# Mamba scan layer: C, B and step-size rows as two time halves on two partition halves; B's diagonal blocks shared evenly by GpSimd and ScalarE

## The edit

The product that makes the rows of C, B and step size (`c_dt_rows`) writes two time halves of 256 steps onto partitions 0 to 63 and 64 to 127, where it wrote 104 partitions by 512 steps. One ScalarE instruction copies both halves, and its bias sets the row of ones that the step size's product needs; three instructions and a memset did this before. The products that read the rows, and the store of C, are split by time half. Of the diagonal blocks, GpSimd now builds half, in two instructions a chunk, and ScalarE the other half, in 32 short instructions: eight after unit 11, eight after unit 12 and 16 after unit 15.

```diff
-        w_cd = sb("w_cd", [P, 2, 104])
+        w_cd = sb("w_cd", [P, 2, 64])
         w_dt = sb("w_dt", [105, 2, P])
+        one_row = sb("one_row", [P, 1])
...
-        rows = over(76, 1)
-        rows_b = over(77, 1)
+        rows = over(76, 1)[:, 0:L // 2]
...
-                sp.dma_start(c_d[par], rows[0:NS, :]).then_inc(s_cd, 16)
+                for th in range(2):
+                    sp.dma_start(c_d[par, :, th * L // 2:(th + 1) * L // 2], rows[64 * th:64 * th + NS, :]).then_inc(s_cd, 16)
...
             def c_dt_rows(t, i):
                 pe.wait_ge(s_u, 2 * t + 2)
                 for h in range(2):
-                    m = mm(pp[0:104, 0, :], w_cd[:, h, :], u[t % 3][:, h, :], start=h == 0, stop=h == 1)
+                    for th in range(2):
+                        m = mm(pp[64 * th:64 * th + 64, 0, 0:L // 2], w_cd[:, h, :], u[t % 3][:, h, th * L // 2:(th + 1) * L // 2],
+                               start=h == 0, stop=h == 1)
                 m.then_inc(s_xd, 1)
 
             def b_columns(t, ahead):
@@ -498,16 +501,20 @@
                 if ahead:
                     pe.wait_ge(s_lv, t + 2)
                 for c in range(4):
-                    m = mm(pp[:, 1, 0:4 * NS].rearrange("p (g c k) -> p c g k", g=2, c=4)[:, c, :, :], rows_b[32:48, P * c:P * c + P], idn[32:48, 32:48],
-                           start=True, stop=True)
+                    for th in range(2):
+                        k = 64 * th
+                        m = mm(pp[k:k + 64, 1, 0:4 * NS].rearrange("p (g c k) -> p c g k", g=2, c=4)[:, c, :, :],
+                               rows[k:k + 32, :].rearrange("p (s c) -> p c s", c=4)[:, c, :], idn[k:k + 32, k + NS:k + 2 * NS],
+                               start=True, stop=True)
                 m.then_inc(s_bt, 1)
 
             def step_size(t):
                 pe.wait_ge(s_rows, t + 1)
                 pe.wait_ge(s_btc, t + 1)
                 for h in range(2):
-                    k = 64 + 32 * h
-                    m = mm(pp[:, h, :], w_dt[k:k + 9, h, :], rows[k:k + 9, :], start=True, stop=True)
+                    for th in range(2):
+                        k = 32 + 64 * th
+                        m = mm(pp[:, th, h * L // 2:(h + 1) * L // 2], w_dt[k:k + 9, h, :], rows[k:k + 9, :], start=True, stop=True)
...
                 if m in (0, 4):
                     pe.wait_ge(s_dg, 2 * t + gp + 1)
-                if m == 4:
-                    pe.wait_ge(s_dga, t + 1)
+                    pe.wait_ge(s_dga, 2 * t + gp + 1)
...
-                A(rows[0:72, :], pp[0:72, 0, :], ACT.Copy)
-                A(rows_b[32:48, :].rearrange("p (c s) -> p c s", c=4), pp[32:48, 0, :].rearrange("p (s c) -> p c s", c=4), ACT.Copy)
-                A(rows[96:104, :], pp[96:104, 0, :], ACT.Copy).then_inc(s_rows, 1)
+                A(rows, pp[:, 0, 0:L // 2], ACT.Identity, bias=one_row[:, :]).then_inc(s_rows, 1)
...
-                A(delta, pp, ACT.Softplus).then_inc(s_del, 1)
+                A(delta.rearrange("p h (t l) -> p t h l", t=2), pp.rearrange("p t (h l) -> p t h l", h=2), ACT.Softplus).then_inc(s_del, 1)
...
-            def diagonals(t):
+            def diagonals(t, gp, c):
                 act.wait_ge(s_btc, t + 1)
-                act.wait_ge(s_set, UNITS * t)
-                for c in range(2, 4):
-                    for j in range(4):
-                        for gi in range(2):
-                            d = A(diag[1][:, c, j, :].rearrange("p (s g) -> p g s", g=2)[:, gi, :], dmask[:, :], ACT.Copy,
-                                  scale=b_t[:, 1, c, 2 * j + gi:2 * j + gi + 1])
-                d.then_inc(s_dga, 1)
+                act.wait_ge(s_set, UNITS * (t - 1) + 12 + 4 * gp)
+                for j in range(4):
+                    for gi in range(2):
+                        d = A(diag[gp][:, c, j, :].rearrange("p (s g) -> p g s", g=2)[:, gi, :], dmask[:, :], ACT.Copy,
+                              scale=b_t[:, gp, c, 2 * j + gi:2 * j + gi + 1])
+                if c == 3:
+                    d.then_inc(s_dga, 1)
...
                     if m == 10 and real(i + 1):
                         copy_du(t + 1, i + 1)
+                    if m in (11, 12) and real(i + 1):
+                        diagonals(t + 1, 0, m - 9)
                     if m == 15 and real(i + 1):
-                        diagonals(t + 1)
+                        for c in (2, 3):
+                            diagonals(t + 1, 1, c)
...
-            def diagonals(t, gp, part):
-                if part == 0:
-                    pool.wait_ge(s_btc, t + 1)
-                    pool.wait_ge(s_set, UNITS * (t - 1) + 12 + 4 * gp)
-                dst = diag[gp][:, 2 * part:2 * part + 2, :, :].rearrange("p c j (s g) -> p (c j) s g", g=2)
+            def diagonals(t, gp):
+                pool.wait_ge(s_btc, t + 1)
+                pool.wait_ge(s_set, UNITS * (t - 1) + 12 + 4 * gp)
+                dst = diag[gp][:, 0:2, :, :].rearrange("p c j (s g) -> p (c j) s g", g=2)
                 one = dmask[:, :].rearrange("p (k s g) -> p k s g", k=1, g=1).to_broadcast([P, 8, 64, 2])
-                col = b_t[:, gp, 2 * part:2 * part + 2, :].rearrange("p c (j s g) -> p (c j) s g", s=1, g=2).to_broadcast([P, 8, 64, 2])
-                d = nc.gpsimd.tensor_tensor(dst, one, col, ALU.mult)
-                if part == 1 or gp == 1:
-                    d.then_inc(s_dg, 1)
+                col = b_t[:, gp, 0:2, :].rearrange("p c (j s g) -> p (c j) s g", s=1, g=2).to_broadcast([P, 8, 64, 2])
+                nc.gpsimd.tensor_tensor(dst, one, col, ALU.mult).then_inc(s_dg, 1)
 
             def layer0(i):
                 t = i + 1
@@ -1083,19 +1090,16 @@
                     if m == 8 and real(i + 1):
                         step_u(t + 1, i + 1)
                     if m == 11 and real(i + 1):
-                        diagonals(t + 1, 0, 0)
-                    if m == 12 and real(i + 1):
-                        diagonals(t + 1, 0, 1)
+                        diagonals(t + 1, 0)
                     if m == 15 and real(i + 1):
-                        diagonals(t + 1, 1, 0)
+                        diagonals(t + 1, 1)
...
-                V.memset(rows[64:P, :], 1.0).then_inc(s_dve0, 1)
-                dve.wait_ge(s_dve0, 17)
...
-    cd_t = np.zeros((2 * P, 104), f)
+    cd_t = np.zeros((2 * P, 64), f)
     cd_t[:, 0:NS] = xp_t[:, DTR + NS:]
-    cd_t[:, 64:72] = cd_t[:, 96:104] = xp_t[:, 0:DTR]
-    cd_t[:, 32:48] = xp_t[:, DTR:DTR + NS].reshape(2 * P, 2, 2, 4).transpose(0, 1, 3, 2).reshape(2 * P, NS)
+    cd_t[:, 32:32 + DTR] = xp_t[:, 0:DTR]
+    cd_t[:, NS:2 * NS] = xp_t[:, DTR:DTR + NS].reshape(2 * P, 2, 2, 4).transpose(0, 1, 3, 2).reshape(2 * P, NS)
...
+    one_at = np.zeros((P, 1), f)
+    one_at[[32 + DTR, 96 + DTR]] = 1
```

More of the change, by code:

```diff
@@ L37, in mamba_sdf_kernel @@
                      d_skip, w_out_t, sw1_t, sb1, sw2_t, sb2, sw3, sb3, mw1_t, mw1_pt, mb1, mw2_bd, mw2_rt, mb2,
-                     mw3_bd, mb3, mw4_bd, mb4, center, group_mean, ones_mean, ident, select, diagonal, pad_mask,
+                     mw3_bd, mb3, mw4_bd, mb4, center, group_mean, ones_mean, ident, select, diagonal, pad_mask, one_at,
                      points, same_group, out):
@@ L206, in mamba_sdf_kernel @@
         act_counts = {s_sq: 1, s_lv: 1, s_rs: 1, s_c3: 1, s_sz: 2, s_u: 2, s_rows: 1, s_btc: 1,
-                      s_del: 1, s_dut: 1, s_dga: 1, s_dA: 2 * UNITS, s_car: UNITS // 2, s_f1l: 2, s_f2l: 1,
+                      s_del: 1, s_dut: 1, s_dga: 2, s_dA: 2 * UNITS, s_car: UNITS // 2, s_f1l: 2, s_f2l: 1,
                       s_t2: 2 * NG, s_t3: NG, s_sg: 1}
@@ L218, in mamba_sdf_kernel @@
             (w_x, w_in_t[:, 0:2 * P]), (w_z[:], w_in_t[:, 2 * P:4 * P]), (tapw, conv_w_t.partition_broadcast(P)), (cb[:], conv_b), (lnw[:], ln_w), (lnb[:], ln_b),
-            (w_cd[:], w_cd_t), (w_dt[64:73], w_dt_t), (w_dt[96:105], w_dt_t), (a_neg[:], a_log), (dsk[:], d_skip),
+            (w_cd[:], w_cd_t), (w_dt[32:41], w_dt_t), (w_dt[96:105], w_dt_t), (one_row[:], one_at), (a_neg[:], a_log), (dsk[:], d_skip),
             (w_out[:], w_out_t), (cen[:], center), (gmean[:], group_mean), (omean[:], ones_mean), (idn[:], ident),
@@ L282, in _ @@
         def _(sp):
-            chunk_zero(sp, {s_out[0]: 16, s_out[1]: 16, s_cd: 16, s_cr[0]: 64, s_cr[1]: 64, **{s: 64 for s in s_dr}})
+            chunk_zero(sp, {s_out[0]: 16, s_out[1]: 16, s_cd: 32, s_cr[0]: 64, s_cr[1]: 64, **{s: 64 for s in s_dr}})
             for k in range(4):
@@ L308, in store_c @@
                     sp.wait_ge(s_cr[gp], 64 * (t - 1))
-                sp.dma_start(c_d[par], rows[0:NS, :]).then_inc(s_cd, 16)
+                for th in range(2):
+                    sp.dma_start(c_d[par, :, th * L // 2:(th + 1) * L // 2], rows[64 * th:64 * th + NS, :]).then_inc(s_cd, 16)
             def replicate_c(t, par, gp):
-                sp.wait_ge(s_cd, 16 * (t + 1))
+                sp.wait_ge(s_cd, 32 * (t + 1))
                 sp.wait_ge(s_ch, UNITS * (t - 1) + 12 + 4 * gp)
```

(26 more changed lines are left out.)

## The program it belongs to

```python
xz = xn @ W_in.T
xin, z = jnp.split(xz, 2, axis=-1)
u = silu(causal_depthwise_conv(xin))          # (B, L, 256)
x_dbl = u @ W_xproj.T
dt, Bm, Cm = jnp.split(x_dbl, [8, 24], axis=-1)    # step size rank 8, 16 states
delta = softplus(dt @ W_dt.T + b_dt)
A = -exp(A_log)
def step(h, xs):
    d_t, B_t, C_t, u_t = xs
    dA = exp(d_t[..., None] * A)
    h = dA * h + (d_t * u_t)[..., None] * B_t[:, None, :]
    return h, einsum('bdn,bn->bd', h, C_t)
y = scan(step) + u * D
return (y * silu(z)) @ W_out.T
```

## The kernel as it stood

| what | value |
|---|---|
| time, median of 3 runs | 9186.32 us (9183.76 to 9192.8) |
| span of the profiled execution | 9187.9 us |
| PE busy (TensorE matmul) | 8745.0 us, 95% |
| DVE busy (VectorE) | 8546.7 us, 93% |
| ACT busy (ScalarE) | 8034.0 us, 87% |
| POOL busy (GpSimd) | 5790.0 us, 63% |
| POOL state times C, L1057 | 2048 instructions, 4818.4 us |
| POOL diagonal blocks, L1074 | 384 instructions, 754.8 us |
| ACT diagonal blocks, L881 | 2048 instructions, 503.9 us |
| DVE scans, L1216 | 3968 instructions in the trace, 4758.8 us |

### Profiler output for the unedited kernel

The page is one execution under the profiler, slowest core; times in us unless marked ns, Lnnn a source line. Parts: engine busy times, 40 slices in busy tenths (PEclk is TensorE's granted clock), DMA queues, the critical chain, the costliest instruction groups (busy, mean ns, idle before and its releaser), DMA issues. The chain is left out here.

```text
span 9187.9 us, 446057 instructions
## 1 busy us (share of the span) xinstructions
PE 8745.0 (95%) x199698; PEld 3699.9 (40%) x199698; DVE 8546.7 (93%) x7166; ACT 8034.0 (87%) x12789; POOL 5790.0 (63%) x2582
## 2 busy tenths in 40 slices
PE   7999999999999999999999999899999999999999
PEld 4555555555555555555555555422222222222221
DVE  7999999999999999999999999889999999999998
ACT  6888888888887888888888888799999999999999
POOL 6999999999999999999999999800000000000000
PEclk9999999999999999999999999999999999999999
DMA  3333333333333333333333333211101101111100
GB/s 118 98 97 89 84 84 88 96 96 93 85 86 82 96 96 97 87 86 81 84 86 85 86 87 84 83 34 34 34 32 33 38 32 32 34 34 32 34 23 19
DMA packets 394196, 638.79 MB, mean 70 GB/s; under 512 B 97872, under 2 KB 98610, under 8 KB 391778
## 3 DMA queue, kind: packets, MB, share of 16 engines
q1 hardware_dynamic: 389184, 608.56, 23.7%
q10 hardware_dynamic: 2498, 1.00, 0.0%
q0 software_dynamic: 608, 0.70, 0.0%
HBM read 270.13 MB, written 71.30 MB: 37 GB/s over the span
## 5 line engine op out<-in xcount | busy, mean ns | idle before, releaser
L1216 DVE TENSOR_TENSOR_SCAN arena<-arena,carried,ps 128x512 f32<-128x512 f32 x3968 | 4758.8, 1259 | 278.8 <-PE ps L533 259.8
L1057 POOL TENSOR_TENSOR arena<-arena 128x1024 f32<-128x1024 f32 x2048 | 4818.4, 2430 | 100.1 <-PE ps L544 42.4
L891 ACT ACTIVATE arena<-arena,a_neg 128x512 f32<-128x512 f32 x4096 | 2662.5, 710 | 10.9 <-DVE arena L1216 4.1
L533 PE MATMUL ps<-arena 64*32 64x128 f32 x131072 | 2307.7, 275 | 62.0 <-DVE arena L1216 40.7
L1288 DVE SCALAR_TENSOR_TENSOR arena<-arena,neg_p 128x2048 f32<-128x2048 f32 x1024 | 2360.1, 2345 | 0.7 <-ACT arena L964 0.7
L533 PEld LDWEIGHTS ps<-arena 64*32 64x32 f32 x131072 | 1850.5, 106 | 1189.5 <-DVE arena L1216 674.8
L999 ACT ACTIVATE arena<-ps,b2t 128x1024 f32<-128x1024 f32 (+1 forms) x2048 | 2042.3, 1067 | 139.1 <-PE ps L715 136.1
L715 PE MATMUL ps<-arena,w2s 32*32 32x512 f32 x32768 | 1443.0, 601 | 103.0 <-ACT arena L999 86.3
L1005 ACT ACTIVATE arena<-ps,bm 128x1024 f32<-128x1024 f32 x1024 | 1184.5, 1157 | 2.4 <-PE ps L728 2.4
L728 PE MATMUL ps<-arena,m 64*32 64x512 f32 x16384 | 1135.6, 601 | 4.2 <-ACT arena L1005 0.9
L544 PE MATMUL ps<-arena,sel 128*32 128x512 f32 x8192 | 1013.0, 613 | 61.1 <-POOL arena L1057 55.8
(11 more groups left out here) (141 smaller groups left out, 5849.8 us busy)
## 6 DMA issues: line engine op xcount, KB each, us to landing
arena<-arena SPq DMA_DIRECT2D x4096, 64.0 KB, 2.4
arena<-c_d SPq DMA_DIRECT2D x1024, 128.0 KB, 3.1
xr<-in_x SPq DMA_DIRECT2D x128, 256.0 KB, 3.3
x_d<-xr SPq DMA_DIRECT2D x128, 256.0 KB, 3.3
xs<-x_d SPq DMA_DIRECT2D x128, 256.0 KB, 4.1
xr<-x_d SPq DMA_DIRECT2D x128, 256.0 KB, 3.6
out<-arena SPq DMA_DIRECT2D x128, 256.0 KB, 2.4
xs<-in_x SPq DMA_DIRECT2D x96, 256.0 KB, 3.3
```

Source lines behind the costliest of these rows:

```text
L533: k = mm(dst, du_t[i % 2][64 * r:64 * r + 64, c, 32 * e:32 * e + 32], diag[gp][64 * r:64 * r + 64, c, j, :], start=True, stop=True)
L891: A(dA[(UNITS * t + m) % DR][:, gi, :], drep[:, e, :], ACT.Exp, scale=a_neg[:, e, 2 * gp + gi:2 * gp + gi + 1]).then_inc(s_dA, 1)
L1057: nc.gpsimd.tensor_tensor(hc[m % CR], H[:, m % HR, :, :], crep[:, 2 * gp:2 * gp + 2, :], ALU.mult).then_inc(s_ch, 1)
L1216: V.tensor_tensor_scan(H[:, m % HR, gi, :], dA[(UNITS * t + m) % DR][:, gi, :], dbu[m % 2].rearrange("p (l g) -> p g l", g=2)[:, gi, :], 0 ...
```

## On the chip

New time over old: 0.9937, so faster.

| | median | lowest to highest | runs |
|---|---|---|---|
| before | 9189.56 us | 9183.76 to 9196.6 | 4 |
| changed | 9132.97 us | 9121.62 to 9135.87 | 4 |

The ratio is 0.9937, 95% interval 0.9923 to 0.9951: 57 us faster, where 140 us were forecast; the time lies inside the stated range. The span of the profiled execution is 9119.8 us.

What follows compares the result with a forecast made beforehand. GpSimd was taken to pace the scan layer at 46.0 us a chunk; 1.2 us of waits gone, a bit given back, left 1.1 us times 128 chunks, 140 us, giving 9046 us, range 8955 to 9150.

Steps and rivals of the forecast that it cites:

- GpSimd as the pace: Scan layer: GpSimd sets the pace, busy 45.1 us of a 46.0 us chunk, against VectorE 43.4 and ScalarE 38.5.
- TensorE waits 1.2 us a chunk for GpSimd; these go, and little more: Scan layer: TensorE's waits for GpSimd ahead of state sums and transposes, 1.2 us a chunk, vanish; ScalarE gives a bit back.
- the strongest way to a slower end: ScalarE's 4 us of new copies delay SiLUs TensorE awaits; chunks grow 0.5 us, to 9250 us; chance of slower 0.11.
- ScalarE rises to about 41.3 us, still under VectorE's 43.4: Per scan chunk, ScalarE gains 3.9 us of short copies, loses two 0.59 us row copies: up 2.8 us.
- VectorE's idle time: Scan layer: VectorE idles 2.3 us a chunk because of TensorE's outer products; these waits stay in part.
- TensorE's split matmuls move the same columns: TensorE in the scan layer: only the eight small products for B's columns double in number, counted as nothing.

## Review

### Why the direction was right and the size wrong

**Main cause of the outcome.** Before, GpSimd alone set the pace of the scan layer (busy 45.11 of a chunk's 45.11 us). The change took its work down to about 43.4 us, but turned only 0.36 to 0.65 us of that into time, because two other limits lie between: ScalarE, which got 16 more copies, and VectorE waiting for TensorE's convolution. A kernel that leaves ScalarE's 16 new copies out (half of the first group's blocks then keep old values) and moves the convolution's last two taps behind the next outer product took 9003.12 us, 2.1% less than before, and its chunk without statistics (below) became 43.30 us with GpSimd full again. The change as made gave 0.63%. What moving the taps would do without GpSimd's relief was not run; GpSimd was full there.

There are two kinds of chunk: in the first half of an image VectorE also takes statistics of the next image, in the second half it doesn't. Without statistics the relief was worth 45.11 - 43.30 = 1.81 us; the change took 0.65 of it (to 44.46), ScalarE's copies held back 0.81 (43.65 without them), the convolution 0.35. With statistics it was worth 45.19 - 44.04 = 1.15 us; the change took 0.36, and the other 0.79 came only when both limits were gone.

**GpSimd as the pace: right.** The prediction read it off 45.1 busy us of a 46.0 us chunk; the 46.0 was a mean that the longer chunks raised. With the rows alone changed, ScalarE's and TensorE's work fell and the chunk stayed at 45.14 us, all of it GpSimd's.

**"TensorE waits 1.2 us a chunk for GpSimd; these go, and little more": the first half right.** Those waits fell from 26.9 to 6.5 us in 1000 us, 0.9 us a chunk. But a new wait of 1.36 us a chunk, for ScalarE's SiLU, came in. The prediction named this as the strongest way to a slower end (there it was to cost 0.5 us a chunk net); it took place. The place of the wait is not what cost the gain: with the product for z issued later the wait moved to the next product that needs ScalarE, and the chunk without statistics stayed at 44.47 us. ScalarE being late is.

**"ScalarE rises to about 41.3 us, still under VectorE's 43.4": the step that failed.** From it the prediction let ScalarE give back about 0.1 us a chunk: 1.2 us of waits gone, 1.1 us of gain. The sum was near enough (ScalarE's busy time rose by 2.0 us, from 38.4 to 40.4, where 2.8 were forecast), the comparison of busy times was not. In this order of work ScalarE can't be busy all of a chunk: it waits for two products that depend on its own earlier work, B's columns (its copy of the rows, then TensorE) and the transposed delta*u (its softplus, then GpSimd's product, then TensorE's transposes). In one chunk without statistics, of the changed kernel first, then of the kernel with the blocks alone moved (start and length in us, engine, line, and in brackets the wait):

```profile
3951.78 0.22 ACT L864 ACTIVATE b_t<-ps 128x64 f32<-128x64 f32 x1 [0.81 <-PE ps L506]
3963.82 1.02 ACT L877 ACTIVATE arena<-ps 128x1024 f32<-128x1024 f32 x1 [2.96 <-PE ps L524]
...
4041.32 0.22 ACT L859 ACTIVATE b_t<-ps 128x64 f32<-128x64 f32 x1 [0.73 <-PE ps L501]
4053.38 1.03 ACT L872 ACTIVATE arena<-ps 128x1024 f32<-128x1024 f32 x1 [2.97 <-PE ps L517]
```

ScalarE has no other wait in these chunks; short gaps between its instructions make up the rest. When ScalarE is the limit, a chunk is its work plus 4.05 us:

| chunk without statistics | chunk us | ScalarE busy | difference | GpSimd busy |
|---|---|---|---|---|
| before | 45.11 | 38.43 | 6.68 | 45.11 |
| the rows alone changed | 45.14 | 37.02 | 8.12 | 45.14 |
| the blocks alone moved | 45.99 | 41.94 | 4.05 | 43.49 |
| the change | 44.46 | 40.41 | 4.05 | 43.36 |
| the change, product for z later | 44.47 | 40.42 | 4.05 | 43.37 |
| the change, convolution's last taps moved | 44.58 | 40.53 | 4.05 | 43.49 |
| the change without ScalarE's new copies | 43.65 | 37.04 | 6.61 | 43.44 |
| the change without those copies, taps moved | 43.30 | 36.91 | 6.39 | 43.30 |

Four kernels share the 4.05 us, though ScalarE's work and the chunk differ by 1.5 us among them; where the difference is larger, another engine was the limit. Had the prediction added to its 41.3 us the 3.4 us of waiting at the transposed product, which it quoted, and the 0.8 us at B's columns, it would have come to 45.5 us, above the 44.0 that it had for GpSimd, and forecast a gain of 0.5 us a chunk on its 46.0.

**VectorE's idle time: told, not priced.** The prediction let VectorE's waits on TensorE "stay in part". About 1.0 us of its 2.3 us a chunk is the convolution ahead of the third unit, which GpSimd's relief does not touch: it is still there after the change. In chunks with the next image's statistics, VectorE's 43.5 us and its waits made 44.83 us, with ScalarE's new copies and without; with the taps moved and those copies gone, 44.04.

**"TensorE's split matmuls move the same columns": right on the columns, wrong on the time of the row product.** Its two time halves go to two halves of the output partitions, each pair of halves starts within 0.01 us in the trace, and the product took 1.10 us in place of 1.96. The Trainium skill, TensorEngine Tiling (Array Packing), section Key Properties, says that different tiles of the array can load weights and multiply in parallel; these starts and this time agree with it. The shorter product bought nothing by itself: with the rows alone changed the chunk stayed at 45.14 us.

**The two parts of the change need each other.** With the rows alone the kernel was 0.2% slower, with the blocks alone 0.7% slower, together 0.63% faster. The blocks take GpSimd's limit down and push ScalarE up to 41.94 us; the rows take ScalarE back to 40.41. The prediction set the two against each other in ScalarE's busy time, but took what was left of the rise for nearly free.

The Trainium skill, Perfetto Trace Analysis, section Identifying the Most-Contended Engine, says that the engine with the highest occupancy is the one to work on first. Before the change that holds here, GpSimd being full. After it, it does not: in the chunk without statistics GpSimd (43.36 us) and VectorE (42.55) were both busier than ScalarE (40.41), and taking 3.4 us from ScalarE shortened the chunk by 0.81 us.

### What to carry to other kernels

Before moving work off a full engine, work out for each other engine its busy time plus the waits that it can't avoid, those for results that hang on its own earlier work in the same round; the largest of these sums is the next limit, and the gain ends there. Two limits at nearly the same height hide each other: take both away in one experiment before calling either harmless. And read such an experiment from single chunks at full clock as well as from the whole time, since falls of TensorE's clock can hide a part: here an estimated 65 us of gain came out as about 30. And a part of a change that buys nothing alone can be what lets the other part pay.

### What the runs showed of the hardware

Splitting one product's output over two halves of the partitions cut it from 1.96 to 1.10 us at the same count of columns; the two halves of a pair start within 0.01 us of each other. One ScalarE copy of 128x256 took 0.454 us, where three copies of 72, 16 and 8 partitions by 512 had taken 0.575 to 0.590 each: among those three the number of partitions hardly mattered.

TensorE's granted clock falls to 1.2 GHz for a few microseconds here and there in the scan layer. In the ordinary chunks (without the start and end of an image) of the kernel before, a chunk with such a fall took 46.2 us on average and one without 45.2; 13 of 88 chunks had one. With the rows alone changed, 25 of 88 had one, at 46.4 against 45.2 us; the mean clock was 0.982 to 0.986 in all ten runs of that kernel, against 0.990 to 0.993 in the kernel before. Its scan layer had 48 falls against 33, and 15 more at about 1.2 us make 18 us, the size of its loss of 0.2%: its chunks at full clock are those of before.

Most falls begin in units 7 and 8, around the time at which TensorE ends the products of B's columns and of the step size: 26 of 28 in the changed kernel's scan layer, and 26 of 33 in the kernel before, where these products are not split. Why the clock falls there, and why it falls more often with the rows alone changed or with ScalarE's new copies left out (51 falls) than with the whole change, was not tested.
